# x loaded in quarters over two DMA queues, the fifth group's dots in the scale table's bank, the first scores weighed in halves, one weight tile ahead of the decay rows, and the last output products over two steps

## The diff under test

x is loaded in four quarters, the even ones issued by ScalarE's queue ahead of its small dt table, the odd ones by SyncE's queue behind the dt weights, each with its own semaphore; it was one quarter and then three, all behind the dt weights. The dots of the fifth group (gi 4) are written to `ps_dt` in place of `ps_tok`, behind the scale table's reader, and the first `to_tokens` no longer waits for their reader, while the first `pair` does. The first group's scores are multiplied by the dots in two halves, in two steps. The wait for the store of the sums, and the reading back, go from step 2 to step 3, behind the load of one more tile. Of the last two output products of step 72 one goes to step 73, and VectorE's addition of the seventh group's output goes behind `by_token`, `read_sums` and `gated` of its step.

```diff
--- before.py
+++ after.py
@@ -198,8 +198,9 @@
     ld_unit = [sem(f"ld_unit{i}") for i in range(NU // BURST)]
-    ld_x0, ld_x, ld_wdt, ld_dtp, ld_par, ld_bcp, ld_d, ld_valid, ld_res, st_cum = sems(
-        "ld_x0 ld_x ld_wdt ld_dtp ld_par ld_bcp ld_d ld_valid ld_res st_cum")
+    ld_x = [sem(f"ld_x{k}") for k in range(KD)]
+    ld_wdt, ld_dtp, ld_par, ld_bcp, ld_d, ld_valid, ld_res, st_cum = sems(
+        "ld_wdt ld_dtp ld_par ld_bcp ld_d ld_valid ld_res st_cum")
     x_hi_done, x_lo_done, x_c_done, const_set, const_done = sems("x_hi_done x_lo_done x_c_done const_set const_done")
@@ -217,7 +218,7 @@
         "f_diff f_abs f_sign dist_sum dist_pe coeff_done formed")
-    pe_half, half_added = sems("pe_half half_added")
+    pe_half, half_added, sc_half = sems("pe_half half_added sc_half")
     ln_st, ln_mv, ln_var, ln_rs, x1_done = sems("ln_st ln_mv ln_var ln_rs x1_done")
@@ -291,7 +292,7 @@
             return [j for j in range(LAST_OUT) if out_step(j) == i]
-        return {UNITS: [LAST_OUT, LAST_OUT + 1], STEPS - 1: [PAIRS - PPG + 1]}.get(i, [])
+        return {UNITS: [LAST_OUT], UNITS + 1: [LAST_OUT + 1], STEPS - 1: [PAIRS - PPG + 1]}.get(i, [])
@@ -302,6 +303,9 @@
         return (ps_proj[0], ps_proj[1], ps_off)[t % 3] if t < FIRST + TOK_LAG else ps_proj[t % 2]
+    def ps_dots(gi):
+        return ps_dt if gi == FIRST - 1 else ps_tok
@@ -402,10 +406,10 @@
         sp.dma_start(wdt_raw[:, :], w_dt).then_inc(ld_wdt, 16)
-        sp.dma_start(xs[:, 0, :], xT[:, 0, :]).then_inc(ld_x0, 16)
-        sp.dma_start(xs[:, 1:KD, :], xT[:, 1:KD, :]).then_inc(ld_x, 16)
-        sp.wait_ge(ld_x0, 16)
+        for k in range(1, KD, 2):
+            sp.dma_start(xs[:, k, :], xT[:, k, :]).then_inc(ld_x[k], 16)
+        sp.wait_ge(ld_x[0], 16)
         load_w(0)
@@ -420,6 +424,8 @@
                 sp.dma_start(cum_dram, cumT[:, OWN:S]).then_inc(st_cum, 16)
+            if i == 3:
                 sp.wait_ge(st_cum, 16)
@@ -533,9 +539,11 @@
+        for k in range(0, KD, 2):
+            nc.scalar.dma_start(xs[:, k, :], xT[:, k, :]).then_inc(ld_x[k], 16)
         nc.scalar.dma_start(dtp[:, :], dt_par).then_inc(ld_dtp, 16)
         for k in range(KD):
-            act.wait_ge(ld_x if k else ld_x0, 16)
+            act.wait_ge(ld_x[k], 16)
             nc.scalar.activation(x_hi[:, k, :], xs[:, k, :], ACT.Copy).then_inc(x_hi_done, 1)
@@ -657,7 +665,7 @@
             dve.wait_ge(const_done, 1)
-            nc.vector.tensor_tensor(dots[:, gi, :, :], ps_tok[:, :].rearrange("p (c l) -> p c l", c=NCH),
+            nc.vector.tensor_tensor(dots[:, gi, :, :], ps_dots(gi)[:, :].rearrange("p (c l) -> p c l", c=NCH),
                                     mask[:, :].rearrange("p (c l) -> p c l", c=NCH), ALU.mult).then_inc(dots_done, 1)
@@ -672,6 +680,16 @@
                                     dots[:, gi, PRIOR, :].unsqueeze(1).to_broadcast([P, HPG, CHUNK]), ALU.mult).then_inc(sc_done, 1)
+        def weigh_first(n):
+            if n == 0:
+                dve.wait_ge(exp_done, 1)
+                dve.wait_ge(dots_done, 1)
+            heads = slice(n * HPG // 2, (n + 1) * HPG // 2)
+            nc.vector.tensor_tensor(scores[0][:, heads, :], scores[0][:, heads, :],
+                                    dots[:, 0, PRIOR, :].unsqueeze(1).to_broadcast([P, HPG // 2, CHUNK]),
+                                    ALU.mult).then_inc((sc_half, sc_done)[n], 1)
@@ -810,8 +828,6 @@
                 out_add(gi)
-            if i == HALF_STEP:
-                out_add(G - 2)
             if i == 3:
@@ -827,6 +843,7 @@
                 gated(QUADS - 1)
+                out_add(G - 2)
@@ -850,8 +867,8 @@
                 dve.wait_ge(tab_done, 1)
-            if i == EXP_SLOTS[0]:
-                weigh_scores(0)
+            if i in (EXP_SLOTS[0], EXP_SLOTS[0] + 1):
+                weigh_first(i - EXP_SLOTS[0])
             gi = scores_at(i, -1)
@@ -977,8 +994,8 @@
         pool.sem_inc(const_done, 1)
-        pool.wait_ge(ld_x0, 16)
-        pool.wait_ge(ld_x, 16)
+        for k in range(KD):
+            pool.wait_ge(ld_x[k], 16)
         nc.gpsimd.tensor_copy(x_c[:, :, :], xs[:, :, OWN - HALO:S]).then_inc(x_c_done, 1)
@@ -1055,8 +1072,11 @@
         def tok_read(t):
-            if t >= 1 and SEQ[t - 1] < G:
+            if t == FIRST:
+                pe.wait_ge(dots_done, FIRST - 1)
+            elif t >= 1 and SEQ[t - 1] < G:
                 pe.wait_ge(dots_done, SEQ[t - 1] + 1)
@@ -1068,9 +1088,12 @@
                 pe.wait_ge(l1p_done, 1)
-            tok_read(t)
+            if gi == FIRST - 1:
+                pe.wait_ge(tab_done, 1)
+            else:
+                tok_read(t)
             for c in range(NCH):
-                last = nc.tensor.matmul(ps_tok[:, c * P:(c + 1) * P], conv[t % CONV][:, c * P:(c + 1) * P], cT[gi % 3][:, :],
+                last = nc.tensor.matmul(ps_dots(gi)[:, c * P:(c + 1) * P], conv[t % CONV][:, c * P:(c + 1) * P], cT[gi % 3][:, :],
                                         start=True, stop=True)
@@ -1106,7 +1129,7 @@
             pe.wait_ge(x_tok_done, j + 1)
-            pe.wait_ge(sc_done, gi + 1)
+            pe.wait_ge(*((sc_half, 1) if j < PPG // 2 else (sc_done, gi + 1)))
             if at == 0 and part == PARTS - 1:
@@ -1114,6 +1137,7 @@
             if j == 0:
+                pe.wait_ge(dots_done, FIRST)
                 pe.wait_ge(tab_done, 1)
@@ -1171,7 +1195,7 @@
         for k in range(KD):
-            pe.wait_ge(ld_x if k else ld_x0, 16)
+            pe.wait_ge(ld_x[k], 16)
             last = nc.tensor.matmul(ps_dt[:, :], wdt_raw[:, k * P:(k + 1) * P], xs[:, k, :], start=k == 0, stop=k == KD - 1)
```

## The program it belongs to

```python
# x: (2, 512, 512); H=128 heads of 64, G=8 groups with state 128, chunks of 128 rows
proj = einsum('bsd,ed->bse', x, in_proj_w)               # gate (8192), hBC (8192 + 2*1024), dt (128)
hBC = silu(causal_conv4(proj_hBC) + conv_b)              # -> hs (8192), B (8x128), C (8x128)
dt = clip(softplus(dt + dt_bias), 0, 100);  A_cum = cumsum(-exp(A_log) * dt)    # within a chunk
Y_diag = (C . B^T * exp(A_cum[l] - A_cum[s]), s <= l) @ (hs * dt)               # own chunk
Y_off  = exp(A_cum[l]) * C . (states carried from earlier chunks)
g = (Y_diag + Y_off + hs * D) * silu(gate)
out = rms_norm_by_group(g) * norm_w @ out_proj_w.T
x = layernorm(x + out)
# FFN: W = base + mean|w - base| * sign(w - base) for w1, w2, w3
x = layernorm(x + (silu(x @ W1.T) * (x @ W3.T)) @ W2.T)
```

## Baseline

| what | value |
|---|---|
| median of 3 runs | 487.9 us (487.56 to 488.27) |
| the profiled execution: its time, its span | 485.86 us, 484.1 us (slowest of 8 cores; 479.3 to 484.1) |
| TensorE busy | 465.9 us, 96% of the span; granted clock 0.997 of full on average |
| VectorE, ScalarE, GpSimd busy | 73%, 68%, 65% |
| from 80 to 420 us | TensorE busy 338.4 of 340 us |
| from 40 to 60 us | TensorE busy 17.75 of 20 us |
| from 442 to 484 us (layer norm, FFN) | TensorE busy 37.13 of 42 us |
| the dt weights (256 KB), issued at 0.81 us | landed 2.7 us after the issue |
| rows of sums for the first scores (1 MB), issued at 32.03 us | GpSimd's first difference starts at 38.11 us |
| GpSimd's w_lo of units 4 and 7 | 28.46 to 29.75 us, 43.75 to 46.12 us |

### Its profile

One profiled execution on the slowest core, in us unless ns is written; L12 is line 12 of the kernel. 1 busy time (PEld: TensorE's weight loads), 2 busy tenths in 40 slices (PEclk: granted clock), 3 DMA queues, 4 the chain that ended last, 5 costly groups with the idle time before them and its releaser, 6 DMA issues.

```text
span 484.1 us, 7113 instructions; the slowest of 8 cores (479.3 to 484.1 us)
## 1 busy us (share of the span) xinstructions
PE 465.9 (96%) x2435; PEld 368.5 (76%) x2435; DVE 355.6 (73%) x572; ACT 330.0 (68%) x577; POOL 316.2 (65%) x200
## 2 busy tenths in 40 slices
PE   3999899999999999999999999999999999999995
PEld 1687787888888888888888788878888888864553
DVE  2698777958695859586867787697867676798952
ACT  3785869886977896789577987689777954321110
POOL 2336656997899889887877788678976866201000
PEclk9999999999999999999999999999999999999998
DMA  6566683696779666966798679977898341189500
GB/s 174 131 196 189 235 240 133 210 272 213 201 236 285 212 202 217 286 193 201 220 303 267 218 213 289 300 241 218 230 283 226 131 132 43 28 244 325 186 0 22
DMA packets 37283, 98.62 MB, mean 204 GB/s; under 512 B 4352, under 2 KB 11136, under 8 KB 36224
## 3 DMA queue, kind: packets, MB, share of 16 engines
q1 hardware_dynamic: 36960, 98.03, 67.1%
q10 hardware_dynamic: 288, 0.13, 0.1%
HBM read 97.82 MB, written 0.33 MB: 203 GB/s over the span
## 4 chain that ended last, share of the span: by engine, by line
PE 72%; issue 10%; DVE 6%; ACT 5%; DMA 5%; SPq 1%; POOL 0%; POOLq 0%; DVEq 0%; ACTq 0%
PE bank L94 15%; PE bank L96 14%; PE bank L95 14%; PE bank L1121 8%; PE bank L1163 6%; PE bank L1084 5%; PE bank L1125 5%; DVE attn L667 2%; DMA w_raw<-in_w_tiles 2%; DVE conv L642 2%; DMA cum_rows<-x_tok 2%; PE bank L1141 1%; PE bank L1175 1%; DMA attn<-in_xT 1%; ACT attn L492 1%
## 5 line engine op out<-in xcount | busy, mean ns | idle before, releaser
L933 POOL TENSOR_TENSOR w_lo<-w_raw,w_hi 128x1024 fp32r<-128x1024 f32 (+1 forms) x71 | 162.9, 2295 | 44.2 <-ACT w_hi L466 44.0
L642 DVE SCALAR_TENSOR_TENSOR conv<-bank,par,conv 128x511 f32<-128x511 f32 (+2 forms) x192 | 143.3, 746 | 11.6 <-ACT conv L471 7.0
L94 PE MATMUL bank<-x_hi,w_hi 128*128 128x512 f32 x284 | 117.9, 415 | 2.2 <-DVE conv L642 1.3
L96 PE MATMUL bank<-x_hi,w_lo 128*128 128x512 f32 x284 | 112.4, 396 | 0.0
L95 PE MATMUL bank<-x_lo,w_hi 128*128 128x512 f32 x284 | 112.0, 394 | 0.0
L682 DVE TENSOR_TENSOR x_tok<-bank,w_tab 128x512 f32<-128x512 f32 x64 | 43.9, 686 | 59.3 <-PE bank L1084 59.1
L471 ACT ACTIVATE conv<-bank,par 128x512 f32<-128x512 f32 x64 | 49.4, 772 | 49.6 <-PE bank L96 49.2
L943 POOL TENSOR_TENSOR f_raw<-f_raw 128x448 f32<-128x448 f32 x48 | 67.0, 1395 | 19.2 <-DMA f_raw<-in_w_ffn 19.1
L466 ACT ACTIVATE w_hi<-w_raw 128x1024 fp32r<-128x1024 f32 (+1 forms) x71 | 71.5, 1007 | 7.7 <-DMA w_raw<-in_w_tiles 7.7
L1121 PEld LDWEIGHTS bank<-x_tok,attn 128*128 128x128 f32 x384 | 52.7, 191 | 18.2 <-issue 14.1
L94 PEld LDWEIGHTS bank<-x_hi,w_hi 128*128 128x128 f32 x284 | 53.5, 188 | 13.0 <-issue 2.5
(11 more groups left out here) (146 smaller groups left out, 744.8 us busy)
## 6 DMA issues: line engine op xcount, KB each, us to landing
w_raw<-in_w_tiles SPq DMA_DIRECT2D x64, 512.0 KB, 6.3
f_raw<-in_w_ffn SPq DMA_DIRECT2D x48, 448.0 KB, 5.8
wo_raw<-in_w_out SPq DMA_DIRECT2D x58, 256.0 KB, 4.8
attn<-cum_rows SPq DMA_DIRECT2D x8, 1024.0 KB, 10.5
w_early<-in_w_ffn SPq DMA_DIRECT2D x4, 896.0 KB, 9.4
attn<-in_w_ffn SPq DMA_DIRECT2D x4, 896.0 KB, 15.2
w_raw<-in_w_tiles SPq DMA_DIRECT2D x8, 256.0 KB, 5.3
wc<-in_w_tiles SPq DMA_DIRECT2D x8, 256.0 KB, 5.3
```

The lines of the kernel that those rows point to most:

```text
L94: nc.tensor.matmul(dst, st_hi, mv_hi, start=first, stop=False)
L96: return nc.tensor.matmul(dst, st_lo, mv_hi, start=False, stop=last)
L642: return nc.vector.scalar_tensor_tensor(out=acc, in0=src[:, lo - d:lo - d + n], scalar=scale, in1=acc, op0=ALU.mult, op1=ALU.add)
L933: nc.gpsimd.tensor_tensor(w_lo[t % SPLIT][:, at], w_raw[t % RAW][:, at], w_hi[t % SPLIT][:, at].bitcast(F32), ALU.subtract).then_inc(w_lo_ ...
```

## Timing with the edit

Run time went down by 0.63%.

| | before | with the change |
|---|---|---|
| median of 10 runs each | 487.88 us | 485.46 us |
| ratio of undisturbed runs | 1 | 0.9937 (95% interval 0.9918 to 0.9957) |
| profiled execution: its time, its span | 485.86 us, 484.1 us | 485.28 us, 483.6 us |
| spans of the 8 cores in the profiled execution | 479.3 to 484.1 us, mean 481.85 | 475.4 to 483.6 us, mean 480.28 |

The ratio is 3.1 us of 487.9 (2.1 to 4.0). The prediction was 484.0 us in a range of 482.2 to 486.2. Two of the ten runs of each kernel were slow, with a lower granted clock on some cores; the medians count them, the ratio does not.

What follows compares the result with a forecast made beforehand. The prediction took TensorE to bound the kernel, so only its own idle time could be won. Its terms, 1.9 + 1.3 + 0.7 = 3.9 us, gave 484.0 us, range 482.2 to 486.2.

Steps and rivals of the forecast that it cites:

- What TensorE gains early is kept: Whole kernel: TensorE is busy 338.4 of 340 us between 80 and 420 us, so its early gains are kept.
- The first quarter and the dt weights land at about 6 us, a gain of 1.9 us: Start: x's first quarter, issued at about 0.8 us beside the dt weights, ends TensorE's 7.89 us wait 1.9 us sooner.
- Between 40 and 60 us, 1.3 of 2.6 us: 40 to 60 us: TensorE's waits for dots' reader 0.9, w_lo 0.8, taps about 0.9 us; 1.3 of 2.6 us counted.
- The 0.8 us for `w_lo`: Between 40 and 60 us: TensorE waits 0.8 us for w_lo, part of the 2.6 us of which 1.3 us is counted.
- The reasoning on the tile: Unit 7's tile leaves before the rows, its split no longer waits for it; GpSimd still does the differences before w_lo.
- counted as a cost for coming later: The 1 MB of rows queues behind unit 7's tile; with GpSimd's differences ahead of w_lo, only 1.3 of 2.6 us counted.
- 0.7 us at the end: Near the end: the output product fills TensorE's 0.8 us wait for x_tok, caused by the addition ahead: 0.7 us gained.
- The way that it could have ended slower: Start and first scores: late quarter and dt weights cost 1.5 us, delayed rows another 1.5: 489.5 us; chance of slower 0.07.

## Afterwards

### Why the prediction was right, and where it missed

The kernel became 3.1 us faster (ratio 0.9937, interval 0.9918 to 0.9957); 3.9 us were forecast, as 1.9 at the start, 1.3 between 40 and 60 us and 0.7 at the end. The direction, the bounding engine and the places were right. Three steps missed: the size of the first term, the way in which the tile's new place helps, and the rule that what TensorE gains early is kept. The total came nearer than its terms, since they missed in both directions: in the traces the stretch between unit 4 and the fifth pair gave 1.7 us, more than the 1.3 forecast for it, the start 0.7 us up to unit 4 instead of 1.9, and 1.0 us was given back.

**The main cause.** TensorE is busy almost throughout, and the change takes waits of it away at three places. The largest is the stretch from unit 4 to the fifth pair's transposition, about 30 to 70 us: 39.2 us instead of 40.9 (mean of cores). TensorE's waits in it fell from 1.94 to 0.42 us. Of that, 0.9 us is the wait for the reader of the fifth group's dots, gone on all cores; 0.4 us is the wait for the taps (0.47 to 0.04), and 0.3 us the wait for ScalarE's output ahead of a group's dots (0.49 to 0.23). Two things carry this, and both are needed: with the fifth group's dots back in the shared bank and the first scores weighed in one piece, the stretch took 40.4 us; with only the first rows back ahead of unit 7's tile it took 40.4 us as well. In time these two left a ratio of 0.9957 (0.9942 to 0.9973) and 0.9955 (0.9937 to 0.9973) where the change has 0.9937, about 1 us each, with intervals that overlap the change's.

**"What TensorE gains early is kept": wrong, 1.0 us was given back between the fifth and the ninth pair.** By the fifth pair the changed kernel is 2.4 us ahead of the one before (68.82 against 71.19 us, mean of cores), by the ninth 1.4 us (92.04 against 93.45); in a second trace of the same program up to there the stretch between them lost 0.6 us. TensorE arrives earlier, but unit 13's weight tile, queued behind 1 MB of rows for the second group, moves forward by less: its `w_lo` starts 1.2 us earlier than before, VectorE's subtraction for the second group 2.4 us. So GpSimd's `w_lo` for it slides onto that subtraction, both reading SBUF. The subtraction takes 2.28 us alone and up to 4.45 us then, 2.15 us plus the time that `w_lo` still runs. VectorE's `x_tok` and the taps come late, and TensorE waits 0.9 and 0.7 us for them on the slowest core. With those rows issued one step later, behind the tile, the overlap was 0 on all eight cores, the stretch fell from 23.2 to 22.1 us and the ratio to 0.9919 (0.9900 to 0.9937). This is shown for the stretch; in time the interval overlaps the change's (0.9918 to 0.9957). The Trainium skill, "SBUF — State Buffer", section "Who interferes with whom", says that a VectorE instruction with two SBUF inputs and a GpSimd one that reads SBUF share a port that is locked, and that the later of the two waits until the first is done. The trace agrees: 2.15 us plus the overlap on every core where GpSimd's `w_lo` was under way.

**"The first quarter and the dt weights land at about 6 us, a gain of 1.9 us": the term was too large.** The first product started at 7.09 us (mean of cores), 0.5 us later than before, and so it did in every run with quarters (6.84 to 7.13 us, against 6.55 and 6.63 without). The likely reason, which no run isolates, is that five transfers now run at once, where the first quarter used to have only the dt weights ahead of it. The prediction read the 7.89 us of one core, the one whose first quarter was the latest of eight (5.59 to 7.89). The gain there is another. Before, the three later quarters had one semaphore, so the second product waited until all of x had landed; now it waits for its own quarter alone. All of x does not land sooner: GpSimd's copy that needs all of it starts at 9.8 us with quarters and at 9.6 us without (means of all traces). Waiting for the rest had cost up to 2.7 us on a core before and 4.5 us in a run of the changed kernel with x loaded as before, against at most 1.8 us in any trace with quarters; unit 0 started at 13.5 and 13.9 us without quarters (means of cores), at 12.6 to 13.6 with them. Quarters alone, put into the kernel before, gave 0.9972 (0.9959 to 0.9986), 1.4 us, of which 0.8 us in the mean span and the rest in the spread between cores. The Trainium skill, "DMA: Bandwidth & Descriptors", section "Issuing engines are not separate DMA queues", says that transfers issued by different engines run on the same DMA engines and interleave, and that a second issuer saves only issue time; the later first product fits that.

**"Between 40 and 60 us, 1.3 of 2.6 us": right in place, 1.7 us in the traces.** The wait for the dots' reader went on all cores (0.9 us). The 0.8 us for `w_lo` was read from the slowest core, the only one that had it; on five others a wait of 0.8 us for ScalarE's output ahead of a group's dots stood in its place. The reasoning on the tile was half right: it did leave before the rows, but unit 7's `w_lo` starts only 0.5 us earlier (mean 41.4 to 40.9 us), less than the 0.7 us by which unit 4 does, since GpSimd does the first differences ahead of it, as was said. The tile's new place helps in two other ways. ScalarE no longer stands still 0.5 to 4.6 us for this tile, with the next tap and the next `w_hi` behind it: with the rows back ahead of the tile, unit 8's `w_lo` started 1.3 us later after unit 4. And the rows, counted as a cost for coming later, mostly miss VectorE: where GpSimd's first differences began just ahead of three small VectorE instructions on SBUF tiles, these took 3.3 us instead of 1.0, and TensorE waited 0.8 to 0.9 us ahead of a group's dots. That happened on 16 of 24 cores in the three traces with the rows first (5 of 8 before) and on 6 of 40 in the five with the tile first (2 of 8 with the change). What each of the two ways is worth no run takes apart.

**"0.7 us at the end": right.** The last stretch fell from 62.0 to 61.3 us, and with the products put back alone it was 62.0 again, 0.8 us of it TensorE's wait for `x_tok`. Layer norm and FFN only shifted.

**The way that it could have ended slower** named a later first quarter and rows delayed behind a tile. Both happened. The first product came 0.5 us later, and the second all the same 0.4 us sooner. GpSimd's first difference started 7.2 us after unit 4 instead of 6.5, and that delay was a gain, as said above.

What stays open: from the ninth pair to `pair` 60 the changed kernel takes 326.9 us against 326.4, and the other runs lie between 326.3 and 327.3. No run isolates this. Nor does one say what the weighing in halves is worth by itself, or whether quarters of x on one queue, each with its own semaphore, would do as much as on two. And the profiled execution before was 2 us below its median, so the stages of the traces add up to 1.6 us while the timed runs give 3.1; the missing 1.5 us cannot be assigned to stages.

### What to carry to other kernels

A wait taken away from the bounding engine moves everything behind it earlier against the loads, and two helpers that used to take turns can then collide: after such a change, look at the next large transfer that stands ahead of a small needed one. Such a collision is no wait in any list, only a longer instruction: compare the duration of one instruction on all cores. An engine that works in order passes one late tile on to work that has all it needs, so look also at what stands behind the tile's reader in its program. Where several transfers feed one chain of products, give each its own semaphore, or the second product waits for the last transfer. With eight cores, read the first arrival on all of them before a wait of the slowest is put down as a gain: the spread may be the larger part.

### What the runs showed of the hardware

- VectorE's 128x2048 subtraction of two SBUF operands: 2.28 us alone, up to 4.45 us when GpSimd's `w_lo` began 0.08 us earlier, 2.15 us plus what was left of GpSimd's instruction. It holds in later groups too: the third group's subtraction (core 5, 114.97 us) took 3.07 us, with 0.92 us left of a `w_lo` that began at 113.48 us. Where VectorE began first, GpSimd paid instead: with the fifth group's dots and the weighing as before, on core 5, the subtraction took 2.28 us and the `w_lo` that began 0.9 us into it 3.65 us instead of 2.40. In both orders the one that comes second does nothing until the first is done. That one, in GpSimd's timeline with the `w_lo` before it:

```profile
61.03 2.42 POOL L950 TENSOR_TENSOR w_lo<-w_raw,w_hi 128x1024 fp32r<-128x1024 f32 x1
69.02 3.65 POOL L950 TENSOR_TENSOR w_lo<-w_raw,w_hi 128x1024 fp32r<-128x1024 f32 x1 [5.57 <-ACT w_hi L472]
```

- A run of several instructions on both sides is held in turn: VectorE's three 128x128 instructions on SBUF tiles take 0.34, 0.35 and 0.29 us alone, and 1.07, 1.12 and 1.12 us when GpSimd's four 128x512 differences (1.04 us each) began 0.13 us earlier (core 6 of the changed kernel).
- Four parallel loads of x beside the dt weights bring the first quarter later and all of x no sooner: first product at 7.0 us instead of 6.6, GpSimd's copy of all of x at 9.8 instead of 9.6. The second product, which then waits for its own quarter alone, starts at 9.1 us instead of 9.5 (means of all cores and runs). Without quarters the second came as late as 12.32 us on a core.
- The eight products of dt in plain fp32 take 5.15 to 6.41 us on different cores of one run in which none of them waits for data in between, at a granted clock of 1.00. The passes are about 0.85 us apart first and 0.43 us later, and the cores differ in when that turns. This alone moves unit 0 by more than 1 us between cores; no run here varies it. The Trainium skill, "TensorE: Matmul & The Clock Gate", section "Part 1: The HAM clock gate (the "warmup" mystery)", says that TensorE starts at 1.2 GHz and is let go to 2.4 GHz by its own activity, at a point that varies between runs: the halved spacing agrees, while the granted clock of the rows reads 1.00 all along.
